# Adding expert outputs into two DRAM sums with accumulating indirect DMAs

**Profiler page.** How to read it: one execution, slowest core, us unless ns; L and a number is a source line. 1 busy time by engine, 2 the same in 40 slices (tenths; PEclk the granted TensorE clock), 3 DMA queues, 4 the chain that set the end, 5 groups by cost and what they waited for, 6 DMA issues and landing times. The chain is left out here.

```text
span 1774.2 us, 31553 instructions
## 1 busy us (share of the span) xinstructions
PE 1399.7 (79%) x7366; PEld 970.1 (55%) x7367; DVE 1299.0 (73%) x2635; ACT 721.0 (41%) x2018; POOL 738.2 (42%) x662
## 2 busy tenths in 40 slices
PE   0044458999999999999587763299999999999565
PEld 0033424666666666678354441277777777777222
DVE  7999825877778688787487673277777777777487
ACT  3354414656466565667132220033333333333233
POOL 7466521212121122210156664466666666666100
PEclk9975578999999999997598895599999999999798
DMA  3000010000000000000100010378777876776696
GB/s 91 0 1 0 0 49 1 1 1 2 1 1 2 3 1 1 1 1 1 64 24 18 24 19 6 100 250 277 260 237 266 280 244 227 240 255 241 248 405 233
DMA packets 51809, 180.75 MB, mean 102 GB/s; under 512 B 14656, under 2 KB 15553, under 8 KB 49410
## 3 DMA queue, kind: packets, MB, share of 16 engines
q1 hardware_dynamic: 21314, 101.80, 17.0%
q0 software_dynamic: 30400, 77.84, 12.7%
HBM read 211.73 MB, written 50.95 MB: 148 GB/s over the span
## 5 line engine op out<-in xcount | busy, mean ns | idle before, releaser
L578 ACT ACTIVATE b_E<-b_pS,b_negmax 128x256 f32<-128x256 f32 x512 | 235.5, 473 | 198.3 <-DVE b_negmax L484 197.9
L1443 PE MATMUL d_pG<-d_W,d_XT 128*128 x1280 | 304.9, 381 | 0.2 <-issue 0.2
L1443 PEld LDWEIGHTS d_pG<-d_W,d_XT 128*128 128x128 f32 x1280 | 231.9, 191 | 25.9 <-issue 0.7
L484 DVE TENSOR_REDUCE b_negmax<-b_pS 128x2 f32<-128x512 f32 x256 | 174.1, 680 | 64.6 <-PE b_pS L639 63.7
L1311 POOL DMA_INDIRECT d_X<-h,d_sourcec x168 | 163.2, 971 | 96.6 <-issue 72.5
L1320 POOL DMA_INDIRECT choices<-d_Y,d_destc x160 | 162.5, 1016 | 85.6 <-issue 73.0
L312 PE MATMUL a_ps<-a_G,a_U 128*64 128x32 f32 x1024 | 58.0, 294 | 161.8 <-DVE a_U L244 128.7
L426 POOL TENSOR_TENSOR b_xr<-b_mulc,b_muls 128x512 f32<-128x512 f32 x32 | 40.5, 1266 | 310.8 <-DVE b_muls L475 310.8
L1457 PE MATMUL d_pY<-d_W,d_interT 128*128 x320 | 165.1, 598 | 3.3 <-DVE d_Y L1279 3.3
L868 POOL DMA_INDIRECT lists<-c_entryc,c_pos x128 | 125.9, 984 | 81.3 <-issue 50.6
L1269 DVE RECIPROCAL d_inter<-d_inter 128x128 f32<-128x128 f32 x160 | 152.4, 952 | 5.5
(11 more groups left out here) (262 smaller groups left out, 2787.7 us busy)
## 6 DMA issues: line engine op xcount, KB each, us to landing
d_W<-in_w_experts SPq DMA_DIRECT2D x160, 768.0 KB
e_G<-choices SPq DMA_DIRECT2D x16, 2048.0 KB, 9.7
h<-y SPq DMA_DIRECT2D x16, 256.0 KB
out<-e_o SPq DMA_DIRECT2D x16, 256.0 KB, 8.5
d_X<-h,d_sourcec POOLq DMA_INDIRECT x168, 3.5
choices<-d_Y,d_destc POOLq DMA_INDIRECT x160, 4.0
a_C<-in_c SPq DMA_DIRECT2D x4, 512.0 KB, 9.7
lists<-c_entryc,c_pos POOLq DMA_INDIRECT x128
```

Of the source, the lines that this page charges most:

```text
L484: V_.tensor_reduce(negmax[:, j % 2, g], pS[:, j % 2, g], AX.X, ALU.max, negate=True).then_inc(s_max, 1)
L578: ins = A_.activation(E[:, j % 2, g, s], pS[:, j % 2, g, s], ACT.Exp, bias=negmax[:, j % 2, g, s:s + 1], accum_out=sums[:, j % 2, g, s:s + 1])
L1443: ins = T_.matmul(pG[:, u % 2, 0:2 * INTER], XT[:, u % 2, j * P:(j + 1) * P], W[:, bass.ds(at, 1), j * 2 * INTER:(j + 1) * 2 * INTER].rear ...
```

**Timings so far.**

| what | value |
|---|---|
| time, median of 3 runs | 1772.95 us |
| the profiled execution: its span | 1774.2 us |
| TensorE busy, share of the span | 79% |
| VectorE busy | 73% |
| bytes moved by DMA | 180.75 MB |
| last stage, from its first load to the end | 1661.7 to 1774.2 us |

**Reference program.**

```python
logits = x @ gate_w.T
topv, topi = jax.lax.top_k(logits, TOP_K)                 # 8 of 64 experts for each token
rw = jax.nn.softmax(topv.astype(jnp.float32), axis=-1).astype(x.dtype)
W = jnp.zeros((N, E), x.dtype).at[jnp.arange(N)[:, None], topi].set(rw)
gu = jnp.einsum('nh,eih->nei', x, gu_w)
gate, up = (gu[..., :I], gu[..., I:])
inter_w = jax.nn.silu(gate) * up * W[:, :, None]
out = jnp.einsum('nei,ehi->nh', inter_w, dp_w)
out = out + sh_g * sh_out                                  # the shared expert
...
h = _layernorm(h + out, axis=-1)
```

**Modification.** The list entry of a (token, choice) pair becomes two words, the token and its routing weight. In the expert stage VectorE multiplies each result row by its weight while it moves it out of PSUM, and the scatter becomes an accumulating indirect DMA: it adds the 128 rows to the tokens' rows of one of two DRAM sums, tiles taking turns. A scatter waits until the one before it into the same sum has landed. Padding entries are no longer left out; they go to 128 spare rows. The mixing stage stores `y` into the first sum and zeros into the second. The last stage loads the two sums, adds them, normalizes and stores, with no matmuls.

```diff
 # mix_phase
-        entryc = sb("entryc", [P, 2, TOPK], I32)
+        entryc = sb("entryc", [P, 2, TOPK, 2], I32)
+                sp.dma_start(d["sum1"].rearrange("(t p) n -> p t n", p=P), bc(pad[:], 1, TILES + 1)).then_inc(zeroed, 16)
+                def store_y(n):
+                    sp.wait_ge(ended, n + 1)
+                    sp.sem_inc(passed_s, 1)
+                    sp.dma_start(y_out[:, bass.ds(n, 1)], y[:, bass.ds(n, 1)]).then_inc(y_stored, 16)
...
-                        do(q, V_.tensor_copy(entryc[:, par], kept(entry)), False)
+                        do(q, V_.tensor_copy(entryc[:, par, :, 0], cst("tokens")[:, bass.ds(n, 1)].to_broadcast([P, TOPK])), False)
...
+                        do(q, V_.tensor_scalar(entryc[:, par, :, 1].bitcast(F32), kept(rw), wsum[:, 1:2], None, ALU.mult), False)
...
 # expert_phase
-                    V_.tensor_copy(Y[:, u], pY[:, u % 2]).then_inc(yr, 1)
+                    V_.tensor_scalar(Y[:, u], pY[:, u % 2], weight[:, bass.ds(t, 1)], None, ALU.mult).then_inc(yr, 1)
...
                     pool.wait_ge(yr, t + 1)
+                    b = (u - LAG_STORE) % RING
+                    if not isinstance(t, int) or t >= SUMS:
+                        before = (b - SUMS) % RING
+                        pool.wait_ge(yl[before], (t - SUMS - before) * PER + 16)
                     pool.sem_inc(passed, 1)
-                    b = (u - LAG_STORE) % RING
-                    G_.indirect_dma_start(d["choices"], bass.IndirectOffsetOnAxis(ap=destc[:, par, u:u + 1], axis=0),
-                                          Y[:, b], None, bounds_check=TOK * TOPK - 1, oob_is_err=False).then_inc(yl[b], 16)
+                    G_.indirect_dma_start(d[f"sum{b % SUMS}"], bass.IndirectOffsetOnAxis(ap=destc[:, par, u:u + 1], axis=0),
+                                          Y[:, b], None, compute_op=ALU.add).then_inc(yl[b], 16)
...
 # combine_phase
+LOTS = (0, 1, 2, 4, 8, 12)
...
+                def statistics(n):
+                    if n in LOTS:
+                        dve.wait_ge(got[LOTS.index(n)], 16 * SUMS)
+                    V_.tensor_tensor(acc(n), parts[:, n, 0], parts[:, n, 1], ALU.add).then_inc(added, 1)
+                    dve.wait_ge(added, n + 1)
+                    do(V_.bn_stats(bn[:, n], acc(n)))
+                    do(V_.bn_aggr(sta[:, n, 0:2], bn[:, n]))
+                    do(V_.tensor_scalar(sta[:, n, 2:3], sta[:, n, 1:2], EPS, None, ALU.add))
+                    V_.reciprocal(sta[:, n, 3:4], sta[:, n, 2:3]).then_inc(varied, 1)
...
+                for k, n in enumerate(LOTS):
+                    to = (LOTS + (TILES,))[k + 1]
+                    for i in range(SUMS):
+                        sp.dma_start(parts[:, n:to, i], d[f"sum{i}"][n * P:to * P, :].rearrange("(t p) n -> p t n", p=P)).then_inc(got[k], 16)
```

More of the change, by code:

```diff
@@ L50, in const_table @@
     parts["count"] = row(np.arange(P))
-    parts["choice"] = p[:, None] * 8 + np.arange(8)[None, :]
+    parts["tokens"] = p[:, None] + P * np.arange(TILES)[None, :]
     parts["coarse"] = row(np.arange(COARSE) * FINE)
@@ L774, in mix_phase @@
         posf, pos = sb("posf", [P, TOPK]), sb("pos", [P, 2, TOPK], I32)
-        entry = sb("entry", [P, TILES * TOPK], I32)
-        entryc = sb("entryc", [P, 2, TOPK], I32)
+        entryc = sb("entryc", [P, 2, TOPK, 2], I32)
         ex, rc, inter = sb("ex", [P, INTER + 1]), sb("rc", [P, 2, INTER + 1]), sb("inter", [P, INTER])
@@ L779, in mix_phase @@
         beforeb, onesb = sb("beforeb", [P, P], BF16), sb("onesb", [P, P], BF16)
-        empty = sb("empty", [P, EXPERTS * TOK // P], I32)
-        pad = sb("pad", [SPARE // TOPK, LEN])
+        empty = sb("empty", [P, EXPERTS * TOK // P, 2], I32)
+        pad = sb("pad", [P, LEN])
+        rw = sb("rw", [P, TILES * TOPK])
         pA = pb("pA", [P, 2, LEN])
         pZ, pX, pR, pC, pI, pD = (pb(n, [P, LEN]) for n in ("pZ", "pX", "pR", "pC", "pI", "pD"))
-        rw, carry = keep["rw"], keep["counts"]
+        carry = keep["counts"]
         loaded, gb_loaded, setup, group, grooted = sem("loaded"), sem("gb_loaded"), sem("setup"), sem("group"), sem("group_rstd")
@@ L789, in mix_phase @@
         s_z, s_ln, s_rt, s_si, s_rk = (sem("dve_" + n) for n in ("z", "norm", "route", "silu", "rank"))
-        Z, LN, RT, SI, RK = 2, 4, 6, 4, 7
+        Z, LN, RT, SI, RK = 2, 4, 6, 4, 8
         z_turned, z_taken, hs_taken, joined = sem("z_turned"), sem("z_taken"), sem("hs_taken"), sem("wo")
@@ L795, in mix_phase @@
         h1_stored, listed = [sem("h1_stored0"), sem("h1_stored1")], [sem("listed0"), sem("listed1")]
+        y_stored, zeroed = sem("y_stored"), sem("zeroed")
         passed, passed_p, passed_s = sem("passed"), sem("passed_pool"), sem("passed_sync")
@@ L826, in _ @@
                 sp.dma_start(Wd[:], d["sh_down"]).then_inc(loaded, 16)
-                sp.wait_ge(emptied, 2)
-                sp.dma_start(d["lists"][0:EXPERTS * TOK].rearrange("(p n) a -> p (n a)", p=P), empty[:]).then_inc(listed0, 16)
-                sp.dma_start(d["lists"][EXPERTS * TOK:].rearrange("n a -> a n"), empty[0:1, 0:P]).then_inc(listed0, 16)
+                sp.wait_ge(emptied, 3)
+                sp.dma_start(d["lists"][0:EXPERTS * TOK].rearrange("(p n) a -> p (n a)", p=P),
+                             empty[:].rearrange("p n a -> p (n a)")).then_inc(listed0, 16)
+                sp.dma_start(d["lists"][EXPERTS * TOK:].rearrange("(o n) a -> o n a", o=1), empty[0:1, 0:P]).then_inc(listed0, 16)
                 sp.dma_start(d["h1"][TOK:, :], pad[:]).then_inc(padded, 16)
+                sp.dma_start(d["sum1"].rearrange("(t p) n -> p t n", p=P), bc(pad[:], 1, TILES + 1)).then_inc(zeroed, 16)
+                sp.dma_start(d["sum0"][TOK:, :], pad[:]).then_inc(zeroed, 16)
                 h1_out = d["h1"][0:TOK, :].rearrange("(t p) n -> p t n", p=P)
+                y_out = d["sum0"][0:TOK, :].rearrange("(t p) n -> p t n", p=P)
                 def store(n, par, late):
@@ L838, in store @@
                     sp.dma_start(h1_out[:, bass.ds(n, 1)], y[:, bass.ds(n, 1)]).then_inc(h1_stored[par], 16)
-                store(0, 0, False)
-                store(1, 1, False)
-                with nc.sync.Fori(1, TILES // 2) as i:
+                def store_y(n):
+                    sp.wait_ge(ended, n + 1)
+                    sp.sem_inc(passed_s, 1)
+                    sp.dma_start(y_out[:, bass.ds(n, 1)], y[:, bass.ds(n, 1)]).then_inc(y_stored, 16)
+                for n in range(4):
+                    store(n, n % 2, n >= 2)
+                with nc.sync.Fori(2, TILES // 2) as i:
                     for par in range(2):
                         store(i * 2 + par, par, True)
+                        store_y(i * 2 + (par - 4))
+                for n in range(TILES - 4, TILES):
+                    store_y(n)
                 for par in range(2):
@@ L846, in _ @@
                 sp.wait_ge(padded, 16)
+                sp.wait_ge(zeroed, 32)
+                sp.wait_ge(y_stored, 16 * TILES)
             @block.gpsimd
             def _(pool):
-                nc.gpsimd.tensor_scalar(empty[:].rearrange("p (t s) -> p t s", s=P), bc(cst("count"), 1, EXPERTS * TOK // P // P),
-                                        float(TOK * TOPK), None, ALU.add).then_inc(emptied, 1)
+                nc.gpsimd.memset(empty[:], 0).then_inc(emptied, 1)
+                pool.wait_ge(emptied, 1)
+                nc.gpsimd.tensor_scalar(empty[:, :, 0].rearrange("p (t s) -> p t s", s=P),
+                                        bc(cst("count"), 1, EXPERTS * TOK // P // P),
+                                        float(TOK), None, ALU.add).then_inc(emptied, 1)
                 nc.gpsimd.memset(pad[:], 0).then_inc(emptied, 1)
@@ L869, in step @@
                                 d["lists"], bass.IndirectOffsetOnAxis(ap=pos[:, par, k:k + 1], axis=0),
-                                entryc[:, par, k:k + 1], None).then_inc(listed[par], 16)
+                                entryc[:, par, k], None).then_inc(listed[par], 16)
                 walk(nc.gpsimd, step)
@@ L888, in _ @@
                 do(st, V_.memset(carry, 0.0), False)
-                for t in range(TILES):
-                    do(st, V_.tensor_scalar(entry[:, t * TOPK:(t + 1) * TOPK], cst("choice"), float(P * TOPK * t), None, ALU.add), False)
                 for t in range(TILES):
@@ L978, in step @@
                             dve.wait_ge(listed[par], (n - par) * 8 * TOPK)
-                        do(q, V_.tensor_copy(entryc[:, par], kept(entry)), False)
+                        do(q, V_.tensor_copy(entryc[:, par, :, 0], cst("tokens")[:, bass.ds(n, 1)].to_broadcast([P, TOPK])), False)
                         dve.wait_ge(s_w8, n + 1)
-                        do(q, V_.reciprocal(wsum[:, 1:2], wsum[:, 0:1]), False)
+                        do(q, V_.reciprocal(wsum[:, 1:2], wsum[:, 0:1]))
+                        do(q, V_.tensor_scalar(entryc[:, par, :, 1].bitcast(F32), kept(rw), wsum[:, 1:2], None, ALU.mult), False)
```

(136 more changed lines are left out.)

**Predicted.** TensorE was taken to bound the expert stage and a VectorE chain the last stage. Terms of -65 us (last stage), +15 (expert stage) and +3 (before it) gave about -47, so 1726 us, range 1695 to 1790.

**After the run.** New time over old: 1.0115, so slower.

The kernel after the change takes 1791.37 us (median of 4 runs, 1789.29 to 1792.66) against 1770.88 us before (4 runs): the ratio is 1.0115, with a 95% interval from 1.0091 to 1.0139. It is about 20 us slower; about 47 us less had been forecast. The profiled executions have spans of 1789.4 and 1774.2 us.

A forecast was written before the change was run, and what follows sets the result against it.

The forecast's parts named there:

- The expert stage: Expert stage: TensorE may begin to wait as the DMA share rises from 0.75; 15 us more allowed.
- the step that failed: Expert stage: scatter waits for one issued 6.3 us earlier; landing takes 4.0 us, so a rise of 2 us fits.
- The DMA engines: Expert stage: adding scatters take about 240 us if adds read their target, 121 as plain writes; DMA share 0.8 to 1.05.
- The last stage: Last stage: without matmuls and scaled adds, 2.2 us a tile on VectorE; 47 us instead of 112.5, 65 saved.
- Ahead of the experts: Before the expert stage: longer list entries, the zeroed sum and extra stores cost perhaps 3 us.
- The way to the other side: Expert stage: adding scatters land in 9 us, 160 tiles lose 1.4 us each, about 1930 us; slower overall given 0.20.

**Why the prediction was wrong.**

The forecast was 1726 us (1695 to 1790), 47 less than before; measured were 1791, 20 more. One step failed and cost 111 us more than allowed; an unforeseen gain ahead of the experts, which was luck, gave back 50 of them.

- **The expert stage: the step that failed.** The forecast allowed 15 us more for it; it took 126.2 us more. The step was: a scatter waits for the one two tiles before, issued 6.3 us earlier, and as a landing took 4.0 us, a rise of 2 us still fits. The landing rose by 1.9 us, to a median of 5.9, and it did not fit. Two things were left out. One is the way from a landing to the start of the next scatter: at least 0.8 us in the trace, and 1.6 on average, because GpSimd issues gathers and scatters in one order and is often still busy when the landing comes. The other is the spread: a median was set against a wait that pays for every late landing, and landings took 6.2 us on average and up to 9.2. Two scatters into one sum were therefore 6.2 + 1.6 = 7.8 us apart, two tiles of 3.92, where 6.3 had been allowed.
- **The main cause.** The kernel makes adds into the same sum follow one another, and a scatter with its add takes too long to land for only two sums. With four sums, where a scatter waits for the one four tiles before, the time fell from 1791.4 to 1703.3 us and the expert stage from 650.3 to 558.6: about 92 of the 126 us. With one sum, in a single run, a tile took 6.12 us. With the add taken out and the waits for the scatter two tiles before kept, the stage took 528.6 us, against 524.1 before: the wait is nearly free where a landing takes 4.8 us and an issue 0.98.
- **Why a landing took longer.** The add itself raised the shortest landing from 2.7 us, as a plain write, to 4.7. Part of the rest comes from the weights that are loaded on the same DMA engines: with only a quarter of them loaded, the median landing fell from 5.9 to 5.2 us and the stage from 650.3 to 567.1 us, still with two sums (a single run).
- **The issue on GpSimd: no term in the forecast.** The add lengthens a scatter's issue from 1.02 to 1.59 us. An operation of that length behind each scatter of the kernel before cost 20.0 us of expert stage, mostly in the drain at its end. That would account for most of the 34 us by which four sums still stay behind the stage before; the other 14 or so are not separated between the issue and the DMA engines, whose share was then 1.01.
- **The DMA engines: the share in the range, the price too low, and not the limit.** The forecast gave the adds up to 120 us more of the DMA engines' time and a share between 0.8 and 1.05. The queue with the scatters took 252 us of 16 engines without the add (15.1% of 1668.6) and 420 us with it (23.5% of 1789.4), for the same 86.41 MB: 168 us more. The DMA share from 1200 to 1600 us was 0.89. The Trainium skill, in "DMA: Bandwidth & Descriptors", Rules for kernel authors, says that an accumulating DMA reads its destination and writes it later, and asks for a wait on the earlier one's semaphore. The longer time fits a further read, but the profile's byte counts do not show one: HBM read 186.70 MB with the add and without it. What fills the 168 us stays open. The share is not what held the stage back: with four sums it was 1.01 and the tiles went faster.
- **The last stage: right, with two small misses that cancel.** Forecast were 47 us for it, 65 less than before; it takes 48.9, 63.6 less. A tile needs 1.99 us on VectorE where 2.2 had been estimated, 32 us for 16 tiles instead of 35. The rest is 17 us instead of 11, since VectorE once waits 6.2 us for ScalarE, which waits for an output buffer.
- **Ahead of the experts: the sign was wrong, by luck in the kernel's favour.** Forecast were 3 us more for longer list entries, the zeroed sum and the stores; the first gather came 47.4 us earlier. The longer entry itself did that: put alone into the kernel before, two-word entries moved the first gather from 1137.6 to 1091.2 us and the time by a ratio of 0.9782. The waits of VectorE for the list scatters, up to 10.5 us each in the trace before, had not been looked at.
- **The way to the other side was named, but its threshold was too high.** Landings of 9 us, for 1930 us, stood in the forecast as an unlikely case. What came was the same mechanism at a median landing of 5.9 us.

So 126 us lost to the order and the issue of the adds stand against 64 us gained in the last stage and 47 us gained ahead of the experts, where no gain had been seen.

**What to carry to other kernels.**

Transfers that must follow one another in n chains start every (time to landing + the way from the landing to the next issue) / n; here that was (6.2 + 1.6) / 2 = 3.9 us, against 3.14 us a tile before. With n = 4 the order no longer held the tiles, and a tile took 3.34 us. Work that sum out with the landing under the new load and its spread, not with the old median. Count in it what the issuing engine has to do in between, and its issue time as well: 1.59 us with the add, 0.98 without. Small scatters deserve a look before any change: whether they carry 4 or 8 bytes was worth 37 us here.

**What the runs showed of the hardware that was not expected.**

- An indirect scatter of 128 rows of 2 KB took 983 ns of GpSimd as a plain write and 1586 ns with an add, in kernels that differ in nothing else; to landing it was 4.8 and 5.9 us (medians; the shortest 2.7 and 4.7). The add also raised the queue's packets from 30432 to 40672, 64 more for each scatter, while the profile counts the same bytes, 86.41 MB in the queue and 186.70 MB read from HBM.
- The DMA share does not tell how much more can be moved: with a quarter of the weights the stretch from 1200 to 1600 us showed 0.91 at 179 GB/s, with four sums 1.01 at 254 GB/s. What the engines do in that time, the profile does not tell.
- Scatters of 4-byte entries landed late, so that VectorE waited up to 10.5 us for one at the last four of 16 tiles, while the DMA share was 0.10 (1000 to 1100 us); scatters of 8-byte entries with the same number of rows never held it up. The cause stays open.
